# Order of the first weight requests in a two-layer fused kernel: base weights from ScalarE's queue, logits' and low-rank weights behind them

## The edit

ScalarE requests the base weights as its first act, waits until they have landed, requests `lg` and `lb`, splits base, `lg` and `lb` as they land, and only then copies y of batch 0. SyncE no longer requests these three; it requests adapter 0 ahead of the three small tables (`seq`, `tok`, `invf`), and adapter 2 ahead of the bias and x. VectorE subtracts base before it makes the angle tables, `lg` and `lb` after them, and makes the second half of the angle tables in step 0. TensorE begins with 20 products over zeros for 14, waits in step 0 for `lg_lo`, which lies behind `base_lo`, once, and no longer within the base product.

```diff
--- before.py
+++ after.py
@@ -231,22 +231,19 @@
 
         sp.dma_start(ids[:, :], t["lora_id"].rearrange("(o b) -> o b", o=1)).then_inc(s_ids, 16)
         sp.dma_start(xT_raw[0], t["xT"][0:1].rearrange("o (k p) n -> p (o k) n", p=128)).then_inc(s_w[0], 16)
-        sp.dma_start(seq_i[:, :], rows(t["seq"], B)).then_inc(s_ang, 16)
-        sp.dma_start(tok[:, :], t["tok"]).then_inc(s_ang, 16)
-        sp.dma_start(invf[:, :], rows(t["invf"], 64)).then_inc(s_ang, 16)
         sp.wait_ge(s_ids, 16)
         first = sp.value_load(ids[0:1, 0:1], min_val=0, max_val=7)
         sp.dma_start(w_raw[0][:, 0:HK2], t["loraT"][bass.ds(first, 1), 0:D // 2].rearrange("o (k p) n -> p (o k) n", p=128)).then_inc(s_w0[0], 16)
         sp.dma_start(w_raw[0][:, HK2:KT], t["loraT"][bass.ds(first, 1), D // 2:D].rearrange("o (k p) n -> p (o k) n", p=128)).then_inc(s_w0[1], 16)
+        sp.dma_start(seq_i[:, :], rows(t["seq"], B)).then_inc(s_ang, 16)
+        sp.dma_start(tok[:, :], t["tok"]).then_inc(s_ang, 16)
+        sp.dma_start(invf[:, :], rows(t["invf"], 64)).then_inc(s_ang, 16)
         sp.dma_start(ident[:, :], t["ident"]).then_inc(s_ident, 16)
         load_w(1)
-        sp.dma_start(lg_raw, t["lgT"].rearrange("(k p) n -> p k n", p=128)).then_inc(s_low_w, 16)
-        sp.dma_start(base_raw[:, :, :], t["baseT"].rearrange("(k p) n -> p k n", p=128)).then_inc(s_base, 16)
-        sp.dma_start(lb_raw, t["loraBT"]).then_inc(s_lb, 16)
         sp.dma_start(iota8[:, :], rows(t["expert"], E0)).then_inc(s_iota, 16)
+        load_w(2)
         sp.dma_start(bias, rows(t["base_b"], D)).then_inc(s_bias, 16)
         load_x(0, 0)
-        load_w(2)
         load_wg(0, 0)
         sp.dma_start(keyno, t["keyno"].rearrange("(o n) -> o n", o=1).to_broadcast([B, L])).then_inc(s_const, 16)
         sp.dma_start(seq_ci[:, :], t["seq"].rearrange("(b o) -> b o", o=1)).then_inc(s_const, 16)
@@ -430,13 +427,7 @@
                 x1T_parts(n - 2)
             y_parts(n)
             if n == 0:
-
-                for half in range(2):
-                    part = slice(HK2 * half, HK2 * (half + 1))
-                    dve.wait_ge(s_whi, 2 + half)
-                    V.tensor_tensor(base_lo[:, part], base_raw[:, part], base_hi[:, part].bitcast(F32), ALU.subtract).then_inc(s_wlo, 1)
-                dve.wait_ge(s_whi, 4)
-                V.tensor_tensor(lb_lo, lb_raw, lb_hi.bitcast(F32), ALU.subtract).then_inc(s_wlo, 1)
+                quarter_on()
             if n > 0:
                 low_parts(n - 1)
             gates(n, None if n == 0 else 1 - slot, rotate_q if n == B - 1 else None,
@@ -446,15 +437,20 @@
             if 2 <= n < 6:
                 tables((n - 2) // 2, n % 2)
 
+        for half in range(2):
+            part = slice(HK2 * half, HK2 * (half + 1))
+            dve.wait_ge(s_whi, 1 + half)
+            V.tensor_tensor(base_lo[:, part], base_raw[:, part], base_hi[:, part].bitcast(F32), ALU.subtract).then_inc(s_wlo, 1)
         dve.wait_ge(s_ang, 48)
         link(V.tensor_copy(seq_f[:, :], seq_i[:, :]))
         link(V.tensor_scalar(pos[:, :], seq_f[:, :], tok[:, 0:1], None, ALU.add))
         link(V.tensor_tensor(ang, pos[:, :].unsqueeze(2).to_broadcast([128, B, 64]),
                              invf[:, :].unsqueeze(1).to_broadcast([128, B, 64]), ALU.mult))
         angles()
-        dve.wait_ge(s_whi, 1)
+        dve.wait_ge(s_whi, 3)
         V.tensor_tensor(lg_lo, lg_raw, lg_hi.bitcast(F32), ALU.subtract).then_inc(s_wlo, 1)
-        quarter_on()
+        dve.wait_ge(s_whi, 4)
+        V.tensor_tensor(lb_lo, lb_raw, lb_hi.bitcast(F32), ALU.subtract).then_inc(s_wlo, 1)
         schedule(step)
         x1T_parts(B - 2)
         return (lambda: low_parts(B - 1)), (lambda: finish(B - 1, 1)), (lambda: x1T_parts(B - 1)), (lambda: dve.wait_ge(s_mst, 16))
@@ -503,11 +499,6 @@
             if n == 0:
                 act.wait_ge(s_red, 1)
                 A.activation(trig[0], red[0], ACT.Sin).then_inc(s_trig, 1)
-                act.wait_ge(s_base, 16)
-                A.activation(base_hi[:, 0:HK2], base_raw[:, 0:HK2], ACT.Copy).then_inc(s_whi, 1)
-                A.activation(base_hi[:, HK2:KT], base_raw[:, HK2:KT], ACT.Copy).then_inc(s_whi, 1)
-                act.wait_ge(s_lb, 16)
-                A.activation(lb_hi, lb_raw, ACT.Copy).then_inc(s_whi, 1)
                 act.wait_ge(s_red, 2)
                 A.activation(trig[1], red[1], ACT.Sin).then_inc(s_trig, 1)
             if n > 0:
@@ -528,9 +519,17 @@
             if n == B - 2:
                 cached_hi()
 
-        y_copy(0)
+        act.dma_start(base_raw[:, :, :], t["baseT"].rearrange("(k p) n -> p k n", p=128)).then_inc(s_base, 16)
+        act.wait_ge(s_base, 16)
+        act.dma_start(lg_raw, t["lgT"].rearrange("(k p) n -> p k n", p=128)).then_inc(s_low_w, 16)
+        act.dma_start(lb_raw, t["loraBT"]).then_inc(s_lb, 16)
+        A.activation(base_hi[:, 0:HK2], base_raw[:, 0:HK2], ACT.Copy).then_inc(s_whi, 1)
+        A.activation(base_hi[:, HK2:KT], base_raw[:, HK2:KT], ACT.Copy).then_inc(s_whi, 1)
         act.wait_ge(s_low_w, 16)
         A.activation(lg_hi, lg_raw, ACT.Copy).then_inc(s_whi, 1)
+        act.wait_ge(s_lb, 16)
+        A.activation(lb_hi, lb_raw, ACT.Copy).then_inc(s_whi, 1)
+        y_copy(0)
         schedule(step)
         x1T_hi(B - 2)
 
@@ -540,12 +539,10 @@
     def tensor(pe, project_kv, project_q):
         PE = nc.tensor
 
-        def product(out, pairs, start=True, stop=True, second=None):
+        def product(out, pairs, start=True, stop=True):
 
             terms = [(a[i], w[j]) for i, j in ((0, 0), (0, 1), (1, 0)) for a, w in pairs]
             for m, (a, w) in enumerate(terms):
-                if second is not None and m == len(pairs):
-                    pe.wait_ge(*second)
                 mm = PE.matmul(out, a, w, start=start and m == 0, stop=stop and m == len(terms) - 1)
             return mm
 
@@ -589,18 +586,16 @@
             if n > 0:
                 low_turn(n - 1)
             if n == 0:
-                pe.wait_ge(s_wlo, 1)
+                pe.wait_ge(s_wlo, 3)
             pe.wait_ge(s_ylo, n + 1)
             product(p_lg[:, 0:NLG], [((yT_hi[:, k, :], yT_lo[:, k, :]), (lg_hi[:, k, :], lg_lo[:, k, :]))
                                      for k in range(KT)]).then_inc(s_lg, 1)
-            if n == 0:
-                pe.wait_ge(s_whi, 3)
-            else:
+            if n > 0:
                 if n == 1:
                     pe.wait_ge(s_wlo, 4)
                 low_out(n - 1, 1 - slot)
             product(p_r[slot][:, :], [((yT_hi[:, k, :], yT_lo[:, k, :]), (base_hi[:, k, :], base_lo[:, k, :]))
-                                      for k in range(KT)], stop=False, second=(s_wlo, 3) if n == 0 else None).then_inc(s_base_mm, 1)
+                                      for k in range(KT)], stop=False).then_inc(s_base_mm, 1)
             if n > 0:
                 x1_turn(n - 1)
             if n == B - 2:
@@ -611,7 +606,7 @@
                 PE.matmul(b_q[:, :], own["mask"][:, 0, 0:128], own["mask"][:, 0, 0:512], start=True, stop=True)
 
         pe.wait_ge(s_zero, 1)
-        zeros(14)
+        zeros(20)
         adapter(0)
         zeros(3)
         pe.wait_ge(s_ident, 16)
```

## What the kernel has to compute

```python
y = einsum('bsi,boi->bso', x, weight[adapter_ids])       # "adapter", 8 batches
logits = einsum('bsd,ed->bse', y, gate_w)                # 8 experts, top 2, softmax -> w_full
result = einsum('bsd,od->bso', y, base_w) + base_b       # "base"
low = einsum('bsd,erd->ebsr', y, lora_A)                 # rank 16 for each expert
result += 2.0 * einsum('ebsr,eor,bse->bso', low, lora_B, w_full)
x = x + result
# then x = x + layer1_ffn(layer1_attention(x))
```

## Where the time went without the edit

| | us |
|---|---|
| median of 3 runs (lowest, highest) | 1238.61 (1237.19, 1240.08) |
| the profiled execution: time | 1239.64 |
| the profiled execution: span | 1237.4 |
| TensorE (PE) busy in the span | 1225.3 (99%) |
| VectorE (DVE) | 859.6 (69%) |
| ScalarE (ACT) | 720.3 (58%) |
| GpSimd (POOL) | 675.3 (55%) |

### Its profile

The page is one execution under the profiler, slowest core; times in us unless marked ns, Lnnn a source line. Parts: engine busy times, 40 slices in busy tenths (PEclk is TensorE's granted clock), DMA queues, the critical chain, the costliest instruction groups (busy, mean ns, idle before and its releaser), DMA issues.

```text
span 1237.4 us, 32486 instructions
## 1 busy us (share of the span) xinstructions
PE 1225.3 (99%) x7162; PEld 1056.0 (85%) x7162; DVE 859.6 (69%) x2203; ACT 720.3 (58%) x1953; POOL 675.3 (55%) x741
## 2 busy tenths in 40 slices
PE   8999999999999999999999999999999999999998
PEld 4778888888888888888888888888888888888887
DVE  4656677676677676677676677676676776776665
ACT  3336656666655666655666655666665666555622
POOL 0546566655566655566655566655566655566300
PEclk9999999999999999999999999999999999999999
DMA  8965434344334344333334333334333434334301
GB/s 276 340 189 151 114 89 113 106 112 109 109 92 114 106 111 111 109 92 111 108 110 113 99 101 108 111 106 117 99 101 107 113 106 117 90 109 106 90 23 46
DMA packets 216778, 143.31 MB, mean 116 GB/s; under 512 B 163875, under 2 KB 177324, under 8 KB 216756
## 3 DMA queue, kind: packets, MB, share of 16 engines
q1 hardware_dynamic: 191476, 77.31, 24.7%
q10 hardware_dynamic: 20160, 48.96, 11.2%
q0 software_dynamic: 5120, 16.78, 4.9%
HBM read 134.43 MB, written 8.53 MB: 116 GB/s over the span
## 4 chain that ended last, share of the span: by engine, by line
PE 96%; DVE 1%; ACT 1%; DMA 1%; SPq 0%; POOL 0%; issue 0%; ACTq 0%; POOLq 0%
PE b_o L1178 18%; PE bank L1150 18%; PE b_y L1165 14%; PE b_q L1123 14%; PE bank L1171 12%; PE b_kv L1112 7%; PE b_q L1133 2%; PE b_kv L560 2%; PE b_o L768 1%; PE bank L549 1%; PE bank L740 1%; PE b_y L549 1%; DMA junk<-in_lgT 1%; PE b_o L549 1%; PE b_kv L1130 1%
## 5 line engine op out<-in xcount | busy, mean ns | idle before, releaser
L1304 ACT ACTIVATE P<-P,nb,rstd 128x640 f32<-128x640 f32 x252 | 231.7, 920 | 324.6 <-DVE nb L1432 318.1
L1426 DVE CUSTOM_DVE_ANT_0 P<-bank,mask 128x640 f32<-128x640 f32 x256 | 211.0, 824 | 121.8 <-PE bank L1150 114.4
L1280 ACT ACTIVATE pT_hi<-bank 128x512 fp32r<-128x512 f32 x320 | 179.5, 613 | 58.9 <-PE bank L1171 58.9
L1408 DVE TENSOR_TENSOR pT_lo<-bank,pT_hi 128x512 fp32r<-128x512 f32 x320 | 201.6, 675 | 1.4 <-ACT pT_hi L1280 1.4
L1534 POOL TENSOR_TENSOR oT_lo<-oT,oT_hi 128x512 fp32r<-128x512 f32 x64 | 82.5, 1289 | 196.2 <-ACT oT_hi L1284 196.1
L1171 PEld LDWEIGHTS bank<-ident,P 128*128 128x128 f32 x1280 | 146.4, 140 | 36.3 <-ACT P L1304 18.3
L1171 PE MATMUL bank<-ident,P 128*128 128x128 f32 x1280 | 174.4, 275 | 0.7 <-ACT P L1349 0.7
L1178 PE MATMUL b_o<-pT_hi,v_hi 128*128 128x512 f32 x320 | 138.3, 432 | 1.3 <-DVE pT_lo L1408 1.3
L1123 PE MATMUL b_q<-wg_hi,xT 128*128 (+1 forms) x512 | 138.2, 391 | 0.0
L1178 PE MATMUL b_o<-pT_lo,v_hi 128*128 128x512 f32 x320 | 126.3, 395 | 0.0
L1178 PE MATMUL b_o<-pT_hi,v_lo 128*128 128x512 f32 x320 | 125.6, 393 | 0.0
(11 more groups left out here) (243 smaller groups left out, 2661.2 us busy)
## 6 DMA issues: line engine op xcount, KB each, us to landing
xT<-x1T_dram ACTq DMA_DIRECT2D x62, 512.0 KB, 4.2
wg_raw<-in_wg SPq DMA_DIRECT2D x71, 320.0 KB, 4.1
raw<-in_kT SPq DMA_DIRECT2D x1024, 16.0 KB
bc<-rden_dram SPq DMA_DIRECT2D x64, 256.0 KB, 3.1
mask<-mask_dram ACTq DMA_DIRECT2D x62, 160.0 KB, 4.4
adapter<-in_loraT SPq DMA_DIRECT2D x5, 1024.0 KB, 7.1
x1T_dram<-base_raw ACTq DMA_DIRECT2D x8, 512.0 KB, 4.6
adapter<-in_xT SPq DMA_DIRECT2D x8, 256.0 KB, 9.2
```

Of the source, the lines that this page charges most:

```text
L1280: A.activation(pT_hi[:, k % NPT], bank[(k % 4) // 2][:, 512 * (k % 2):512 * (k % 2) + 512], ACT.Copy).then_inc(s_pth, 1)
L1304: A.activation(P[:, h], P[:, h], ACT.Exp, bias=nb[:, h:h + 1], scale=rstd[:, par, h:h + 1], accum_out=den[:, h:h + 1]).then_inc(s_ex, 1)
L1408: V.tensor_tensor(pT_lo[:, k % NPT], bank[(k % 4) // 2][:, 512 * (k % 2):512 * (k % 2) + 512], pT_hi[:, k % NPT].bitcast(F32), ALU.subtrac ...
L1426: V.tensor_tensor_reduce(out=halves(P[:, h]), in0=bank[h % 2][:, :].rearrange("p (t n) -> p t n", t=2)[:, :, 0:NKEY // 2], in1=halves(mask ...
```

## Timing with the edit

Change in run time: +0.24%.

| | us |
|---|---|
| kernel before, median of 20 runs | 1238.32 |
| changed kernel, median of 20 runs (lowest, highest) | 1241.35 (1239.34, 1243.86) |
| ratio, 95% interval | 1.0024 [1.0018, 1.0031] |
| the profiled execution of the changed kernel: time, span | 1242.31, 1240.1 |

The kernel became 3.0 us slower; 1237.1 us had been forecast, a gain of 1.4. In 10 of the 20 runs of the changed kernel the mean granted clock of TensorE was 0.997 to 0.999, and their median is 1242.3 us; in the other 10 it was 1.0, with a median of 1240.6 us. In all 50 runs of the kernel before that were taken beside the experiments it was 1.0. One of the 12 runs with 20 products over zeros alone, further down, took 2022.54 us at a mean clock of 0.556 and is left out of its ratio.

What follows compares the result with a forecast made beforehand. After the start TensorE was taken to bound the kernel; 1.7 us gained from adapter 1 on, less 0.3 us for its later start, gave a gain of 1.4 us: 1237.1 us, range 1234.2 to 1239.6.

Steps and rivals of the forecast that it cites:

- the change acts on the first 25 us alone: Start of the kernel up to the end of the first base product at 24.77 us: only there would the change act.
- That the end of the first base product carries over to the whole kernel: End of the first stage: by whatever time the first base product's end moves, the whole kernel moves.
- The start that was reckoned from: Kernel before, as profiled: adapter 1 starts at 15.29 us when its xT lands; the first base product ends at 24.77.
- Adapter 1 at 15.6 us: Adapter 1's start, from 15.29 us: 1.6 MB of weights ahead of or beside its xT transfer cost 0.3 us.
- From adapter 1 on, 7.7 us for 9.4: Adapter 1 to first base product's end: waits of 0.84 and 0.26 us and the broken-up product go, gaining 1.7 us.
- The y copy ends near 13.3 us and is hidden: ScalarE's y copy, now behind the low-rank split, ends near 13.3 us, hidden behind the wait for adapter 1's weights.
- The six further products over zeros: TensorE's start: they end near 8.5 us; adapter 0 starts 0.8 us later than 7.66, hidden behind adapter 1's weights.
- The strongest way to the other side: Adapter 0's weights held up, adapter 1's to 18 us: first stage ends 1 us later, 1239.7 us; slower given 0.09.

## Afterwards

### Why the prediction was wrong

The main cause: the request of the base weights (1 MB) from ScalarE's queue at the very start moved the landing of other transfers in the first 45 us, and TensorE paid for it there. Moved alone into the kernel before, this one request made it 1240.02 us for 1238.21 (ratio 1.0015, 1.0006 to 1.0024), 1.8 of the 3.0 us. Its profile puts 1.1 us of that on a later end of the first base product (24.47 us, for the 23.4 reckoned below) and 0.8 us on a wait behind a store that landed late, at 45 us.

A second part is TensorE's lower clock after an idle time. In 10 of the 20 runs of the changed kernel the mean granted clock was below 1.0, and they have a median of 1242.3 us; the others have 1240.6. With the idle time filled by more products over zeros all 11 runs had the full clock and a median of 1240.80 us. The two parts overlap: with the base request moved alone, 7 of the 11 runs were below 1.0 too. At full clock the base request alone costs 1.4 us (1239.6, of 4 runs only, for 1238.2) of the changed kernel's 2.3. Which of the other statements makes the remaining 0.9 us (the logits' and low-rank requests on ScalarE's queue, the small tables behind adapter 0, ScalarE's new order) was not tried one by one.

Four steps of the prediction failed: that the change acts on the first 25 us alone; the term of 0.3 us for adapter 1's later start; the y copy (ScalarE's copy of y of batch 0, which TensorE then turns) taken as hidden; and the clock, which stood in the sum at nothing.

Point by point:

- **That the end of the first base product carries over to the whole kernel** was right as far as it went. In eight profiles the time, less that end and less what TensorE then waited behind a late store, is 1214.7 to 1215.1 us. The claim that the change acts on the first 25 us alone was wrong: in all six profiles in which ScalarE requested base, TensorE lost 0.8 to 2.4 us more near 48 us (in one of them near 58 us), behind a store of x1T (layer 0's result, turned) that took 7.5 us and more, and in neither of the two in which SyncE requested it.
- **The start that was reckoned from** was not the usual one. The prediction took adapter 1 at 15.29 us and the end of the product at 24.77 from an execution of 1239.64 us, 1.3 us above the median. Another execution with the same order of transfers, of 1237.73 us (the kernel before with 20 products over zeros), had 13.98 and 22.84. Reckoned back from the median, 1238.3 - 1214.9, the end usually lies near 23.4 us. The transfer that ends the wait, adapter 1's xT, landed at 13.3 and 15.2 us in the two, asked for at the same time.
- **"Adapter 1 at 15.6 us"**, where it had started at 15.29, is the term of the sum that was sized too small. Its xT landed at 16.2 us in the changed kernel. With the y copy put ahead of the small splits, so that nothing else held it, adapter 1 started at 16.42 us. Against the execution of 1239.64 us that is 1.1 us and not 0.3, and against that of 1237.73 us 2.4. The 1.6 MB put ahead of or beside it were foreseen; that the small tables would now fall into the busy time was not. The stretch from 8 to 10 us of the changed kernel (PE busy and instructions, granted clock, DMA share, GB/s), in which 437 of 695 packets were under 512 B:

```profile
8.00:10.00 2.00, 1.88 (x6) 1.00 0.67 203
```

and the same stretch of the kernel before with 20 products over zeros at the start:

```profile
8.00:10.00 2.00, 2.00 (x7) 1.00 1.02 333
```

  In the kernel before the same tables (`seq`, `tok`, `invf`) were moved around 3 to 5 us, while the transfers in all were at 62 GB/s. All five profiles with the tables behind adapter 0 have 165 to 203 GB/s from 8 to 10 us, the three others 302 to 333. Among these is the one with base requested early but the tables left in their old place (329 GB/s), where xT landed at 14.9 us. The Trainium skill, "DMA: Bandwidth & Descriptors", Specifications, asks for 512 bytes and more in a transfer for the full rate; these rows agree with it (203 GB/s with 437 of 695 packets below that, 333 with 29 of 449), without showing that it is the reason. How much of the delay this slow stretch makes, and how much the logits' and low-rank weights beside it, was not tried.
- **"From adapter 1 on, 7.7 us for 9.4"**, a gain of 1.7 us, was right as to TensorE's own work: with the y copy first it took 7.81 us (16.42 to 24.23). The 9.4 is 9.5 by the rows themselves (15.29 to 24.77). But 8.86 us (13.98 to 22.84) is what the order of before took in its better execution, so that against that execution the step gives back 1.05 us, and adapter 1 comes 2.4 us later.
- **"The y copy ends near 13.3 us and is hidden"** failed in the profiled run, and by the clocks in about half of them. The copy stands behind the split of the second low-rank weights, whose landing was put at 12 us and came at 14.6 in the profiled run; the copy ended at 15.8. TensorE was idle for 3.06 us, adapter 1 started at 18.25 us, 2.1 us after its xT had landed, and the granted clock then lay at its lower level until 20 us. From the turning of y to the end of the product it took 10.9 us; with the idle time filled 9.1 us. That is 1.9 us for the clock, a price the prediction did not have in its sum at all. The Trainium skill, "TensorE: Matmul & The Clock Gate", What's actually happening, has an idle engine fall to 1.2 GHz; the 0.50 in the stretches from 17 to 20 us agrees. In a profile in which those weights came earlier (split begun at 13.27 us, idle time 1.8 us) the clock stayed at 1.0. But the y copy's place is not the only way to the lower clock: with it put ahead of the small splits 3 of 11 runs still had a mean clock of 0.999.
- **The six further products over zeros** cost nothing that shows, as said: alone they made 1.0002 (0.9993 to 1.0010).
- **The strongest way to the other side** named the right place, adapter 1's weights, but priced it at 1 us and stopped there. The stores of a later step and the clock were missing, and the range ended 1.8 us below the median.

So a typical run of the changed kernel at full clock comes out about like this: the first base product ends near 24.2 us for 23.4 (+0.8), and 0.8 to 1.6 us are lost behind the store: 1.6 to 2.4 us, where the runs at full clock show 1240.6 - 1238.3 = 2.3. The 23.4 is reckoned back and not seen in a trace.

Open: why that store takes longer. In all profiles that have the loss, SyncE requested adapter 4 at 26.7 to 27.4 us, 0.4 to 3.2 us behind the end of the first base product, and in the two without it at 28.9 and 31.3 us, 6.1 and 6.5 us behind. Also, in the first 6.4 us after the store's request all transfers together moved 376 and 368 GB/s in the two without the loss, and 315 to 352 GB/s in the six with it; so the store did not lose to faster loads, but the whole was slower. Both are only coincidences; holding adapter 4's request back was not tried. Holding adapter 6's request back until the store had landed left the store at 7.6 us and made the kernel 1.5 us slower.

### What to carry to other kernels

A start bound by transfers can vary: two executions with the same order of transfers differed by 1.9 us in the end of the first base product. So take the place that a change acts on from more than one execution, or correct the profiled one by its distance to the median, before gains of 1 us are reckoned. A larger request put into an idle stretch of another engine's queue is not free: ask what lands later (here adapter 0's weights and the logits' weights), which small transfers it pushes into the busy time, and how far the first queue now runs ahead of its stores. And don't put the statement that feeds the critical engine behind a wait for data that it doesn't need: in the profiled run the y copy behind the low-rank weights turned a late landing into idle time and then into a lower clock.

### What the runs showed of the hardware that had not been expected

- The same 256 KB request at the same time, in the same order of transfers, took 8.5 us in one execution and 6.6 us in another; the two kernels differ only in six products over zeros.
- An idle time of TensorE of 3.06 us, from 12.9 us on, was followed by nearly 4 us at half the clock, which cost 1.9 us; one of 1.8 us in another profile was not followed by a lower clock.
- The first 512 KB store of layer 0's result took 6.4 and 6.6 us in the two profiles with base in SyncE's queue and 7.5 to 8.4 us in the six others, and holding back the largest load asked for beside it left it at 7.6 us. The cause is open.
